# Two layers in one launch: reordered stage between the layers, outputs turned on TensorE, conversions on ScalarE, six weight buffers

**Profile.** How to read it: one execution, slowest core, us unless ns; L and a number is a source line. 1 busy time by engine, 2 the same in 40 slices (tenths; PEclk the granted TensorE clock), 3 DMA queues, 4 the chain that set the end, 5 groups by cost and what they waited for, 6 DMA issues and landing times. The chain is left out here.

```text
span 2284.3 us, 43252 instructions
## 1 busy us (share of the span) xinstructions
PE 1939.4 (85%) x17023; PEld 1251.0 (55%) x17023; DVE 1771.9 (78%) x2708; ACT 1252.1 (55%) x1674; POOL 1056.5 (46%) x899
## 2 busy tenths in 40 slices
PE   4499999999998999999689999655888999988786
PEld 3267777777766777777555555332335455543332
DVE  6489999999999999999387776596875655567752
ACT  4577666666666666666234443410454555457575
POOL 2456666676666667664110000527770000028773
PEclk9799999999999999999899999875999999999897
DMA  4399999999999999999850000117207544722321
GB/s 129 103 166 174 170 172 162 171 165 168 165 167 163 169 163 168 167 168 169 170 207 0 0 0 0 64 66 189 67 14 160 137 122 119 159 86 86 90 80 53
DMA packets 750408, 282.69 MB, mean 124 GB/s; under 512 B 683234, under 2 KB 738582, under 8 KB 748554
## 3 DMA queue, kind: packets, MB, share of 16 engines
q1 hardware_dynamic: 737930, 254.89, 56.9%
q0 software_dynamic: 12288, 25.21, 3.8%
HBM read 82.64 MB, written 46.33 MB: 56 GB/s over the span
## 5 line engine op out<-in xcount | busy, mean ns | idle before, releaser
L711 DVE TENSOR_TENSOR a_rows<-a_probs,a_rows 128x1024 f16<-128x1024 f32 x272 | 526.1, 1973 | 6.3 <-ACT a_rows L758 5.7
L1629 DVE TENSOR_REDUCE s_pmax<-s_MX 128x1 f32<-128x512 f32 (+3 forms) x640 | 366.2, 607 | 183.9 <-PE s_MX L1400 90.5
L750 ACT ACTIVATE a_probs<-a_S,a_negmax 128x1024 f32<-128x1024 f32 (+7 forms) x384 | 316.8, 863 | 322.6 <-DVE a_negmax L696 167.7
L1549 ACT ACTIVATE s_PT<-s_ST 128x1024 f32<-128x1024 f32 (+3 forms) x320 | 278.5, 895 | 287.6 <-PE s_ST L1422 177.0
L628 PE MATMUL a_S<-k_part,acc 128*128 128x512 f16 (+3 forms) x1920 | 386.2, 349 | 11.6 <-POOLq L562 6.4
L647 PE MATMUL a_O<-v_part,x 128*128 128x129 f16 x4368 | 276.5, 225 | 41.7 <-DVE a_out L705 30.6
L647 PEld LDWEIGHTS a_O<-v_part,x 128*128 128x128 f16 x4368 | 265.4, 100 | 51.4 <-DVE a_out L705 37.9
L1400 PE MATMUL s_MX<-s_ks,s_qs 102*128 102x512 bf16 (+3 forms) x640 | 226.0, 374 | 74.9 <-DVE s_pmax L1629 52.8
L694 DVE TENSOR_REDUCE a_piecemax<-a_S 128x1 f32<-128x1024 f32 (+7 forms) x256 | 252.7, 987 | 42.2 <-PE a_S L628 31.4
L758 ACT CAST a_rows<-a_probs 128x1024 f16<-128x1024 f32 x272 | 271.9, 1048 | 19.5 <-DMA x<-a_rows 11.4
L628 PEld LDWEIGHTS a_S<-k_part,acc 128*128 128x128 f16 x1920 | 174.0, 98 | 160.8 <-ACT a_probs L750 7.6
(11 more groups left out here) (210 smaller groups left out, 3286.2 us busy)
## 6 DMA issues: line engine op xcount, KB each, us to landing
xe<-zeros SPq DMA_DIRECT2D x8, 1024.0 KB, 17.2
s_rows<-xe SPq DMA_DIRECT2D x32, 256.0 KB, 3.1
ye<-s_res SPq DMA_DIRECT2D x32, 256.0 KB, 2.2
s_qs<-qd SPq DMA_DIRECT2D x96, 64.0 KB
s_wgu<-in_gate SPq DMA_DIRECT2D x32, 192.0 KB, 3.2
s_wgu<-in_up SPq DMA_DIRECT2D x32, 192.0 KB, 3.9
s_wd<-in_down SPq DMA_DIRECT2D x32, 192.0 KB, 4.2
s_ks<-kd SPq DMA_DIRECT2D x18, 256.0 KB
```

The source lines that it names most:

```text
L711: v.tensor_tensor(rows[:, n % NR, HALF:], probs[:, n % NP, :], rows[:, n % NR, 0:HALF], ALU.subtract).then_inc(s["rows_low"], 1)
L750: ins = act.activation(probs[:, n % NP, here], S[USE["piece", n] % NS][:, here], ACT.Exp, bias=negmax[:, u % 4, e:e + 1])
L1549: act.activation(PT[:, u % 2, 2 * pr:2 * pr + 2, q0:CH], ST[pr][:, :, q0:CH], ACT.Exp).then_inc(s["exp_done"], 1)
L1629: ins = v.tensor_reduce(pmax[:, j % 2, hd, tt, r:r + 1], MX[n % 2][:, 0:w], AX.X, ALU.max)
```

**Timings so far.**

| | before |
|---|---|
| median of 3 runs | 2288.22 us (2287.9 to 2290.24) |
| the profiled execution, own time | 2286.14 us |
| its span | 2284.3 us, mean granted clock 0.934 |
| PE / DVE / ACT / POOL busy | 85% / 78% / 55% / 46% |
| setup stage | to about 81 us |
| layer 0 attention | about 81 to 1120 us |
| layer 0 MLP | about 1135 to 1425 us |
| stage between the layers | about 1425 to 1545 us |
| layer 1 stream | to the end |

**Reference program.**

```python
# layer 0, attention
xn = (x - mu) * rsqrt(var + EPS) * gamma
q = rope(xn @ Wq) * scale;  k = rope(k);  k, v = split(xn @ Wkv)
attn = softmax(where(causal, neg, q @ k.T));  out = (attn @ v) @ Wo
# layer 1, attention
q, k, v = x @ Wq + bq, x @ Wk + bk, x @ Wv + bv      # 16 heads of 16
ctx = softmax(q @ k.T / sqrt(16) + alibi) @ v;       out = ctx @ Wo + bo
# layer 1, experts
probs = softmax(xf @ router_weight);  topw, topi = top_k(probs, 8);  topw /= topw.sum()
# place of a token in its expert's queue = how many earlier (token, choice) pairs chose that expert
valid = pos < CAP;  xe[expert, pos] = xf[tok]
h = silu(xe @ gate_proj) * (xe @ up_proj);  ye = h @ down_proj
out[tok] += where(valid, ye[expert, pos], 0) * topw
```

**Patch.**

- Setup: six weight buffers instead of two, so all but the last two blocks are loaded without a wait; ScalarE makes two high parts in each of three rounds; the split x is spilled in two halves, the first as soon as it is ready.
- Layer 0 attention: the output of a unit is turned by TensorE transposes into a score buffer (PSUM), from which ScalarE copies it, instead of by a DMA; the turned output joins the rotation of the three score buffers. The high part of the queries, the high part of the unpacked weights and the scaling of the scales move from GpSimd to ScalarE.
- Between the layers: values are computed between the projections and copied by ScalarE, without their bias, which is added to the context later; the exponential comes after the first projection; the running sum over 16 tiles becomes a sum over groups of four, with more products on TensorE, placed after the twelfth projection; the 16 rounds of three small steps become three steps over all tiles, in bf16.

```diff
+        NW = 6
...
-                if n >= 2:
-                    sp.wait_ge(s["wide_free"], n - 1)
+                arrived = s[f"wide_in{n % NW}"]
+                if n >= NW:
+                    sp.wait_ge(s["wide_free"], n - NW + 1)
                 if n < 4:
                     for q in range(4):
-                        sp.dma_start(wide[:, n % 2, :, P * q:P * (q + 1)],
-                                     io["Wq"][4 * n + q].rearrange("(k p) n -> p k n", p=P)).then_inc(s[f"wide_in{n % 2}"], 16)
+                        sp.dma_start(wide[:, n % NW, :, P * q:P * (q + 1)],
+                                     io["Wq"][4 * n + q].rearrange("(k p) n -> p k n", p=P)).then_inc(arrived, 16)
                 else:
                     rows = slice(4 * DH * (n - 4), 4 * DH * (n - 3))
-                    sp.dma_start(wide[:, n % 2].rearrange("p k n -> p (k n)").rearrange("p (h c) -> p h c", h=4),
-                                 io["Wo"][rows, :].rearrange("(h d) c -> d h c", d=DH)).then_inc(s[f"wide_in{n % 2}"], 16)
+                    sp.dma_start(wide[:, n % NW].rearrange("p k n -> p (k n)").rearrange("p (h c) -> p h c", h=4),
+                                 io["Wo"][rows, :].rearrange("(h d) c -> d h c", d=DH)).then_inc(arrived, 16)
 
             load_wide(0)
             load_wide(1)
             sp.dma_start(cos[:], io["cos"]).then_inc(s["rope_in"], 16)
             sp.dma_start(sin[:], io["sin"]).then_inc(s["rope_in"], 16)
-            for n in range(2, 6):
+            for n in range(2, 8):
                 load_wide(n)
-            sp.wait_ge(s["x_low"], NT // 2)
-            for part in range(2):
-                sp.dma_start(mem.xTd[part], xT[part][:]).then_inc(s["x_out"], 16)
-            for n in range(6, 8):
-                load_wide(n)
-            sp.wait_ge(s["x_out"], 2 * 16)
+            for half in range(2):
+                sp.wait_ge(s["x_low"], NT // 4 * (half + 1))
+                for part in range(2):
+                    now = slice(N // 2 * half, N // 2 * (half + 1))
+                    sp.dma_start(mem.xTd[part][:, :, now], xT[part][:, :, now]).then_inc(s["x_out"], 16)
+            sp.wait_ge(s["x_out"], 4 * 16)
...
-                if n < 4:
-                    act.wait_ge(s[f"wide_in{n % 2}"], 4 * 16 * (n // 2 + 1))
-                else:
-                    act.wait_ge(s[f"wide_in{n % 2}"], 2 * 4 * 16 + 16 * (n // 2 - 1))
+                act.wait_ge(s[f"wide_in{n % NW}"], 4 * 16 if n < 4 else 16 if n < NW else 5 * 16)
+                if n >= 4:
...
                 elif e[0] == "k":
+                    if n < 3:
+                        wide_high(2 + 2 * n)
                     keys(n)
                 else:
                     values(n)
                     if n < 3:
-                        wide_high(2 + n)
-            for n in range(5, 8):
-                wide_high(n)
+                        wide_high(3 + 2 * n)
...
-        for u in range(len(UNITS)):
-            USES += [("piece", 2 * u), ("piece", 2 * u + 1)]
-            if u in ASK:
-                USES.append(("ask", ASK[u]))
+        for k in range(STEPS):
+            if k <= LAST:
+                USES += [("piece", 2 * k), ("piece", 2 * k + 1)]
+                if k in ASK:
+                    USES.append(("ask", ASK[k]))
+            USES += [("turn", u) for u in split(k)]
...
-            pe.wait_ge(s["probs_done" if kind == "piece" else "qraw_in"], what + 1)
+            pe.wait_ge(s[{"piece": "probs_done", "ask": "qraw_in", "turn": "ot_in"}[kind]], what + 1)
+
+        def turned(n):
+
+            return S[n % NS][:, 0:2 * DH].bitcast(F16)
...
-            def turn_output(u):
-                w = 2 * len(sides(u))
-                if u >= 3:
-                    sp.wait_ge(s["y_step"], u - 2)
-                sp.wait_ge(s["o_split"], u + 1)
-                sp.dma_start_transpose(oT[:, u % 3, 0:w], orow[:, u % 2, 0:w * DH]).then_inc(s[f"ot_in{u % 3}"], 16)
...
-                    own(pool.tensor_tensor(straight, straight, crossed, ALU.add))
-                    own(pool.tensor_copy(high, straight))
+                    pool.tensor_tensor(straight, straight, crossed, ALU.add).then_inc(s["q_summed"], 1)
                 else:
+                    pool.wait_ge(s["q_high"], m + 1)
...
-                    own(pool.tensor_scalar(scl[:], scl[:], WSCALE * 2.0 ** 14, None, ALU.mult))
+                    pool.wait_ge(s["scl_ready"], b + 1)
                 pool.wait_ge(s["fields_ready"], 2 * b + nib + 1)
-                own(pool.tensor_tensor(val, bits[:, nib].bitcast(F16), scl[:], ALU.mult))
+                pool.tensor_tensor(val, bits[:, nib].bitcast(F16), scl[:], ALU.mult).then_inc(s["w_scaled"], 1)
+
+            def weights_low(b, nib):
+                pool.wait_ge(s["w_high"], 2 * b + nib + 1)
                 high, low = (mem.W[nib][part][:, :, P * b:P * (b + 1)] for part in range(2))
-                own(pool.tensor_copy(high, val))
                 own(pool.tensor_tensor(low, val, high, ALU.subtract))
...
-                    pool.wait_ge(s[f"ot_in{(u - 2) % 3}"], 16 * ((u - 2) // 3 + 1))
+                    pool.wait_ge(s["o_turned"], u - 1)
...
+            def turn_output(u):
+                w = 2 * len(sides(u))
+                n = USE["turn", u]
+                pe.wait_ge(s["o_split"], u + 1)
+                slot_free(pe, n)
+                for i in range(w):
+                    ins = pe.transpose(turned(n)[:, P * i:P * (i + 1)], orow[:, u % 2, DH * i:DH * (i + 1)], ident16[:])
+                ins.then_inc(s["o_turned"], 1)
...
-                pe.wait_ge(s[f"ot_in{u % 3}"], 16 * (u // 3 + 1))
+                pe.wait_ge(s["ot_in"], u + 1)
...
+                for u in split(k):
+                    turn_output(u)
...
+            def take_turned(u):
+                w = 2 * len(sides(u)) * DH
+                act.wait_ge(s["o_turned"], u + 1)
+                if u >= 3:
+                    act.wait_ge(s["y_step"], u - 2)
+                act.copy(oT[:, u % 3].rearrange("p i n -> p (i n)")[:, 0:w], turned(USE["turn", u])[:, 0:w]).then_inc(s["ot_in"], 1)
+
+            def queries_high(m):
+                w = CH * len(GROUPS[ASKS[m][0]])
+                act.wait_ge(s["q_summed"], m + 1)
+                act.copy(qT[0][:, m % 3, 0:w], qraw[:, 0:w]).then_inc(s["q_high"], 1)
+
+            def scale_block(b):
+
+                act.wait_ge(s["scl_in"], 16 * (b + 1))
+                act.mul(scl[:], scl[:], WSCALE * 2.0 ** 14).then_inc(s["scl_ready"], 1)
+
+            def weights_high(b, nib):
+                act.wait_ge(s["w_scaled"], 2 * b + nib + 1)
+                act.copy(mem.W[nib][0][:, :, P * b:P * (b + 1)], val).then_inc(s["w_high"], 1)
+
+            act.copy(ident16[:], mem.ident[:]).then_inc(s["ident_set"], 1)
+            for m in range(2):
+                take_queries(m)
+                queries_high(m)
             for k in range(STEPS + 1):
+                if k - 4 in ASK:
+                    queries_high(ASK[k - 4])
+                if k - 2 in FIELDS:
+                    weights_high(*FIELDS[k - 2])
+                if k in FIELDS and FIELDS[k][1] == 0:
+                    scale_block(FIELDS[k][0])
                 for g in finished(k - 1):
                     take_tiles(g)
+                for u in split(k - 1):
+                    take_turned(u)
...
+        def VALUES_AT(n):
+
+            return range(2 * (n - 1), 2 * n) if 1 <= n <= NT // 2 else range(0)
...
+            def places():
+
+                pe.wait_ge(s["mask_ready"], 1)
+                for t in range(NT):
+                    g, r = t // TPC, t % TPC
+                    ins = pe.matmul(LP[:, t, :], before[:], mask[:, t, :], start=True, stop=(t == 0))
+                    for e in range(r):
+                        ins = pe.matmul(LP[:, t, :], ones[:], mask[:, TPC * g + e, :], start=False, stop=(g == 0 and e == r - 1))
+                    if g:
+                        ins = pe.matmul(LP[:, t, :], ones[:], seen[:, g, :], start=False, stop=True)
+                ins.then_inc(s["pos_done"], 1)
+
+            def project(n):
+                a, m, i = n // (KT * NC), n // NC % KT, n % NC
+                if n >= 3:
+                    pe.wait_ge(s["p_out"], n - 2)
+                for j in range(KT):
+                    ins = pe.matmul(MP[n % 3][:], w["qk"[a]][:, j, P * m:P * (m + 1)], mem.xT[:, j, CH * i:CH * (i + 1)],
+                                    start=(j == 0), stop=(j == KT - 1))
+                ins.then_inc(s["proj_done"], 1)
+
+            def values(t):
                 if t >= 2:
                     pe.wait_ge(s["v_free"], t - 1)
                 for j in range(KT):
                     ins = pe.matmul(VALUES[t % 2], mem.xT[:, j, P * t:P * (t + 1)], w["v"][:, j, :], start=(j == 0), stop=(j == KT - 1))
                 ins.then_inc(s["v_done"], 1)
+
+            for n in range(2 * KT * NC):
+                project(n)
+                if n >= 1:
```

(138 more changed lines are left out.)

**Forecast.** The prediction took VectorE to set the pace in layer 0's attention, with TensorE soon the limit after the change. Attention, setup and the stage between the layers summed as 2288 - 20 - 9 - 12 = 2247 us, 8 in 10 between 2218 and 2270.

**Outcome.** Faster: a run takes 1.4% less time than it did.

The changed kernel takes 2256.53 us (median, 2251.43 to 2257.18), the kernel before 2288.06 us: ratio 0.9859, 95% interval 0.984 to 0.9877, 31.5 us less. The profiled execution took 2257.18 us, its span is 2255.3 us at a mean granted clock of 0.953 (0.934 before).

A forecast was written before the change was run, and what follows sets the result against it.

The forecast's parts named there:

- That VectorE was held up by GpSimd in the attention: Layer 0 attention: VectorE's subtraction loses 0.9 us each to GpSimd; moving casts away saves 0.3 us a unit.
- the halving: Layer 0 attention: TensorE's added transposes, 0.37 us a unit, soon make it the limit; 0.15 us x 131 units = 20 us kept.
- this coupling: Layer 0 attention: third score buffer and ScalarE's waits on TensorE couple engines, 0.4 us a unit, +52 us, 2319 us; slower at 0.04.
- Setup, 9 us forecast: Setup: TensorE stands still 22.7 us behind late weight blocks; six buffers and an early spill give 9 us back.
- Between the layers, 12 us forecast: Between layers: VectorE's chain loses running sum, exponential wait and some small steps; places wait behind projections; 12 of some 30 us.

**Why the total was right and its parts were not.**

The forecast was 2247 us within 2218 to 2270; measured were 2256.5 us. The main cause of the 31.5 us is the stage between the layers: put alone into the kernel before, it took 20.7 us off. The new setup alone took off 5.9 us. That leaves about 5 us for layer 0's attention, from which the largest part of the gain, 20 us, had been forecast. That the total came out is in part luck: the attention fell 15 us short and the setup 3.5, and the stage between the layers gave 9.3 us more than forecast.

- **That VectorE was held up by GpSimd in the attention, and that moving casts away would relieve it: right.** The forecast priced this at 0.3 us a unit by GpSimd's share of lost work, 39 us for its 131 units, and then kept half. With only the conversions moved to ScalarE (and the outputs still turned by the DMA) the attention went from 1049.8 to 1012.6 us: 37 us, about 0.28 us a unit, the price before the halving. Two errors met in that price. VectorE itself got more: its subtraction went from 2099 to 1802 ns (500 to 800 us), and with two of them a unit that is 0.6 us; over the whole stage VectorE's busy time fell by 56 us (966.1 to 909.7). The excess over the shortest one, 1209 ns, fell by a third (from 0.89 to 0.59 us) although GpSimd's work per unit fell by less than a fifth (from 200 us for 79 subtractions to 175 us for 83 of them). But of the 56 us only 37 reached the stage; by the other 19 VectorE is idle longer (83.7 us, now 102.9).
- **That TensorE's four transposes would use up its free time and halve the gain: wrong, this is the step that failed.** Four idle transposes a unit, with no buffer taken, cost 3.7 us of attention, at 292 of 300 us busy. What costs is the place the turned output takes in the rotation of three score buffers. A unit has two pieces of scores; with the turned output as a third use, each piece gets the same buffer that it had one unit earlier, and TensorE must wait for that piece's exponentials. Leaving the third place empty, with no work added at all, cost 44 us. In the changed kernel the turning costs 32 us, against the 19 us that the halving had allowed: 37 us given, 32 us taken back. Why the real turning costs 12 us less than the empty place is open; it also takes 136 transposes off the DMA. The forecast had named this coupling, at 0.4 us a unit (52 us), as the way to a slower kernel, and set it outside the likely case; with the place left empty it was 0.3 us a unit.
- **Clock.** The granted clock of the attention rose from 0.98 to 1.00 (400 to 700 us). In 400 to 420 us of before, where it was 0.91, VectorE was busy 19.8 of 20 us and TensorE 17.0, so VectorE set the pace there too. How much of the 37 us came by way of the clock was not separated.
- **Setup, 9 us forecast, 5.5 to 5.9 measured: the direction right, the reading too wide.** The forecast put TensorE's whole 22.7 us of standing still down to weight blocks loaded one by one. Only the 12.8 us behind the last values were of that kind, and of these only 4.1 us were waits for blocks; the rest was mainly ScalarE's and GpSimd's work on the last three. The 12.8 us went to 2.4, but ScalarE's high parts moved into the chain of keys and values, which now ends 5.0 us later.
- **Between the layers, 12 us forecast, 21.3 measured: the mechanism right, undersized.** VectorE's chain lost 24.7 us, and 3.3 us came on behind it. To the mask's sums it is 20.1 us shorter (41.3 us, now 21.2), as forecast: the exponential's wait fell from 11.7 to 1.5 us, and a sum over groups of four with two additions replaced the running sum's 14. The 16 rounds of four small instructions took 40.1 us; one comparison of 8.7 us, one product of 4.9 and one reduction of 8.7 do their work in 22.3, the comparison already ahead of the wait for the places, and the fourth instruction, the copy of the values, is now on ScalarE. That is 17.8 us, of which the forecast took only "some". The cost that it did foresee, the wait for places behind twelve projections, is there: 11.75 us, where 0.75 was.
- **That what a stage gains is gained at the end: right.** The stream after it takes 738.1 us and 738.2 us (735.9 to 738.9 in the other runs); of the MLP's 297.7 and 300.3 us the second lies 1.1 us beyond the other runs (297.0 to 299.2 us), and why was not looked into.

The fastest kernel here is then the one without the turning on TensorE: 2222.7 us, where the kernel before took 2285.6 on the same chip, against 2256.5 us with it, where the kernel before took 2288.1.

**What to carry to other kernels.**

Before work is put into a buffer that others rotate through, write down which use each place followed before and which it follows after: a third use of three buffers that served two pieces a step takes the look-ahead from one and a half steps to one, and that can cost more than the work itself (here 44 us for the place, 3.7 us for the transposes). When an engine at 97% is relieved of a tenth and the loop keeps its pace, look for a wait that was small before (here TensorE for exponentials: 8 us, in front of the query products, then 55 us in front of the scores, in the same stretch). Price the stages apart and check them apart; a total that fits says little about its terms.

**What the runs showed of the hardware.**

VectorE and GpSimd hold each other up by whole instructions. A GpSimd subtraction of 128x512 that takes 1.15 us took 9.28 us when it began 0.4 us after VectorE's comparison of 8.69 us, and ended 1.0 us after it. In the kernel before, in the same stage, 14 sums of 128x64 on VectorE took 1076 ns each in the median and 191 ns at the least, beside GpSimd subtractions of 1.15 us in a row:

```profile
L1160 DVE TENSOR_TENSOR seen<-seen,mask x14: 191/1076/1090, 1485.4 to 1499.0; 128x64 bf16<-128x64 bf16 x14
```

Layer 0's subtraction shows the same in its spread (500 to 800 us, ns at the least, in the median and at the most; before, then after). Its mean fell from 2099 to 1758 ns because more than half of them now meet nothing, and not because each got a little faster:

```profile
L711 DVE TENSOR_TENSOR a_rows<-a_probs,a_rows x79: 1209/2052/3384, 499.6 to 798.8; 128x1024 f16<-128x1024 f32 x79
```

```profile
L734 DVE TENSOR_TENSOR a_rows<-a_probs,a_rows x78: 1210/1219/3381, 502.0 to 794.9; 128x1024 f16<-128x1024 f32 x78
```

The Trainium skill, page "SBUF — State Buffer", section "Who interferes with whom", says that a VectorE instruction with two inputs in SBUF contends with a GpSimd instruction that reads SBUF, and that the port pair they share is an exclusive lock. These traces agree. The same section says that a VectorE instruction with one SBUF input outside its two-port modes does not contend. That agrees too: beside the 8.69 us reduction GpSimd's subtractions kept their 1.15 us. So the running sum's 14 small steps were dear because of their neighbour and not by their size (the 16 rounds behind them had no GpSimd work beside them), and a long VectorE instruction with two inputs can stop GpSimd for all its length.
